# Transposed causal probabilities through two PSUM banks in turn instead of three

**Profile.** One profiled execution on the slowest core, in us unless ns is written; L12 is line 12 of the kernel. 1 busy time (PEld: TensorE's weight loads), 2 busy tenths in 40 slices (PEclk: granted clock), 3 DMA queues, 4 the chain that ended last, 5 costly groups with the idle time before them and its releaser, 6 DMA issues. The chain is left out here.

```text
span 461.0 us, 8220 instructions
## 1 busy us (share of the span) xinstructions
PE 424.5 (92%) x2950; PEld 312.6 (68%) x2958; DVE 335.1 (73%) x671; ACT 262.9 (57%) x608; POOL 219.1 (48%) x203
## 2 busy tenths in 40 slices
PE   7999899787998989999999988887999999999995
PEld 4584577564674568788878864555777777777773
DVE  5866789775434678888988878777866866876862
ACT  2521666322773569999989942227566556655642
POOL 4418999620674297334000007304646655665662
PEclk9999999988899999999999999978999999999999
DMA  7100000000000365200000004200201202200001
GB/s 256 50 1 1 0 3 1 1 1 1 0 0 1 74 156 121 64 1 2 1 4 1 2 2 136 70 1 0 70 5 64 70 1 69 70 0 1 1 0 45
DMA packets 8200, 15.57 MB, mean 34 GB/s; under 512 B 1376, under 2 KB 3936, under 8 KB 8032
## 3 DMA queue, kind: packets, MB, share of 16 engines
q1 hardware_dynamic: 8016, 14.64, 11.0%
q10 hardware_dynamic: 144, 0.41, 0.3%
HBM read 9.80 MB, written 0.52 MB: 22 GB/s over the span
## 5 line engine op out<-in xcount | busy, mean ns | idle before, releaser
L423 POOL TENSOR_TENSOR fal<-probT,fah 128x512 fp32r<-128x512 f32 x64 | 84.6, 1322 | 74.2 <-ACT fah L573 74.2
L527 ACT ACTIVATE probT<-ps,snm 128x512 f32<-128x512 f32 (+3 forms) x128 | 66.4, 530 | 14.2 <-DVE snm L827 14.0
L939 DVE TENSOR_TENSOR probT<-sg,ps 128x512 f32<-128x512 f32 x64 | 43.9, 686 | 36.6 <-ACT sg L582 36.0
L582 ACT ACTIVATE sg<-ps 128x512 f32<-128x512 f32 x64 | 38.0, 595 | 51.0 <-PE ps L259 50.9
L257 PE MATMUL ps<-xnTh,fwh 128*128 128x512 f32 x128 | 54.7, 427 | 3.6 <-DVE probT L941 3.6
L1194 PE MATMUL ps<-khead,reps 96*128 96x368 f32 (+4 forms) x224 | 50.8, 326 | 3.4 <-POOL khead L396 1.0
L827 DVE TENSOR_REDUCE snm<-ps 128x2 f32<-128x512 f32 (+2 forms) x64 | 51.3, 822 | 1.7
L259 PE MATMUL ps<-xnTh,fwl 128*128 128x512 f32 x128 | 51.6, 403 | 0.0
L258 PE MATMUL ps<-xnTl,fwh 128*128 128x512 f32 x128 | 51.4, 402 | 0.0
L322 POOL TENSOR_SCALAR vare<-mv 128x4 f32<-128x4 f32 x12 | 2.8, 229 | 94.9 <-DVE mv L609 94.9
L396 POOL TENSOR_TENSOR khead<-kreps,cst 96x512 fp32r<-96x512 f32 x32 | 32.3, 1038 | 30.5 <-PE ps L1194 21.5
(11 more groups left out here) (208 smaller groups left out, 917.2 us busy)
## 6 DMA issues: line engine op xcount, KB each, us to landing
fw<-in_fgu SPq DMA_DIRECT2D x8, 512.0 KB, 3.7
reps<-qhigh SPq DMA_DIRECT2D x16, 128.0 KB, 2.4
fw<-in_fdn SPq DMA_DIRECT2D x8, 256.0 KB, 3.9
w<-in_w SPq DMA_DIRECT2D x1, 1024.0 KB, 8.7
kreps<-xnTh SPq DMA_DIRECT2D x16, 64.0 KB, 2.1
reps<-qlow SPq DMA_DIRECT2D x8, 128.0 KB, 2.4
wts<-in_wts SPq DMA_DIRECT2D x1, 520.0 KB, 7.0
x<-in_x SPq DMA_DIRECT2D x2, 256.0 KB, 2.9
```

The costliest lines, as they stand in the source:

```text
L423: pool.tensor_tensor(fal[:, k % 2, i], fa[:, k % 2, i], fah[:, k % 2, i].bitcast(F32), ALU.subtract).then_inc(f_al, 1)
L527: last = act.activation(sprob[:, par, j, at:at + w], ps[:, 2 * par + j, at:at + w], ACT.Exp, bias=snm[:, par, m + j:m + j + 1], accum_out= ...
L582: act.activation(sg[:, n_ % 2], ps[:, 2 * (n_ % 2)], ACT.Silu).then_inc(f_s, 1)
L939: link(dve.tensor_tensor(fa[:, k % 2, i], sg[:, n_ % 2], ps[:, 6 + k % 2], ALU.mult))
```

**Old kernel.**

| what | value |
|---|---|
| time, median of 3 runs | 463.24 us (462.94 to 464.87) |
| the profiled execution | 462.98 us, span 461.0 us |
| TensorE matmul (PE) busy | 424.5 us, 92% |
| VectorE (DVE) busy | 335.1 us, 73% |
| ScalarE (ACT) busy | 262.9 us, 57% |
| mean granted TensorE clock | 0.978 of full speed |
| transposes (L1215) | 320 instructions, 44.2 us, 276 ns each |
| copies by VectorE (L837) | 32, median 548 ns |

**Reference program.**

```python
q = (x @ Wq).reshape(b, s, h, hd).transpose(0, 2, 1, 3)   # k, v alike
dist = jnp.clip(jnp.abs(r[None, :] - r[:, None]), 0, CLIP)
a_k = rel_emb[dist]
scores = jnp.einsum('bhqd,bhkd->bhqk', q, k) * a_k
scores = jnp.where(causal, -jnp.inf, scores)
attn = jax.nn.softmax(scores / np.sqrt(hd), axis=-1)
ctx = jnp.einsum('bhqk,bhkd->bhqd', attn, v)
return ctx.transpose(0, 2, 1, 3).reshape(b, s, h * hd) @ Wo + bo
...
x = x + _L0_attn_ref(_layernorm(x, axis=-1), ...)    # layer 0: attention, cross-attention, experts
x = x + _L1_attn_ref(_layernorm(x, axis=-1), ...)    # the part above
x = x + _L1_xattn_ref(...); x = x + _L1_ffn_ref(...)
```

**Patch.** The transposes rotate over banks 4 and 5 instead of 4, 5 and 6; bank 6 is unused in this stage. There are two semaphores for the copies instead of three, and the transposes of unit m wait for the copy of unit m - 2 instead of m - 3. Which engine copies which unit (m % 3) stays, as do the eight places in SBUF and every engine's order.

```diff
-        s_pt = [sem(f"s_pt{i}") for i in range(3)]
+        s_pt = [sem(f"s_pt{i}") for i in range(2)]
...
-                    act.activation(unit(m)[:, 0:w], ps[:, 4 + m % 3, 0:w], ACT.Copy).then_inc(s_pt[m % 3], 1)
+                    act.activation(unit(m)[:, 0:w], ps[:, 4 + m % 2, 0:w], ACT.Copy).then_inc(s_pt[m % 2], 1)
...
-                    dve.tensor_copy(unit(m)[:, 0:w], ps[:, 4 + m % 3, 0:w]).then_inc(s_pt[m % 3], 1)
+                    dve.tensor_copy(unit(m)[:, 0:w], ps[:, 4 + m % 2, 0:w]).then_inc(s_pt[m % 2], 1)
...
-                        if m >= 3:
-                            pe.wait_ge(s_pt[m % 3], m // 3)
+                        if m >= 2:
+                            pe.wait_ge(s_pt[m % 2], m // 2)
                         elif m:
-                            pe.wait_ge(p_low[1], m + 1)
+                            pe.wait_ge(p_low[1], 2)
                         pe.wait_ge(s_e, m + 1)
                         for i in range(UNIT[kind] // P):
-                            last = pe.transpose(ps[:, 4 + m % 3, i * P:(i + 1) * P], sprob[:, par, j, i * P:(i + 1) * P], ident)
+                            last = pe.transpose(ps[:, 4 + m % 2, i * P:(i + 1) * P], sprob[:, par, j, i * P:(i + 1) * P], ident)
                         last.then_inc(s_t, 1)
...
-                        pe.wait_ge(s_pt[m % 3], m // 3 + 1)
+                        pe.wait_ge(s_pt[m % 2], m // 2 + 1)
```

**Predicted.** TensorE was taken to bound the 104 us causal attention. Waits of 0.5 and 0.4 us, 0.9 a repetition, times 8 give 7.2 us; less about 1, +6.3 us on 463.3: 469.5 us, range 466.5 to 473.

**Effect.** Slower: a run takes 1.5% more time than it did.

With two banks the kernel took 470.81 us (median of 4 runs, 469.14 to 472.71), before 464.06 us (median of 4, 462.94 to 464.88): ratio 1.0153, 95% interval 1.0117 to 1.0189. The profiled execution took 469.14 us, with a span of 467.2 us against 461.0.

What follows compares the result with a forecast made beforehand.

Steps and rivals of the forecast that it cites:

- TensorE is the limit, so a new wait is mostly added: Causal attention, 104 us: TensorE is busy 38.89 of 40 us and 42.62 of 45, so new waits mostly add time.
- Ten of the twelve units find their bank free, some by 0.1 to 0.2 us: Transposes in each repetition of about 13.2 us: ten of twelve units need not wait for the copy two units back.
- Unit 0 is 0.5 us late, unit 9 0.4: Transposes of units 0 and 9 wait for VectorE's copies of units 10 and 7: 0.9 us a repetition in sum.
- Times 8: The twelve-unit pattern repeats 8 times in the causal attention, so 0.9 us a repetition makes 7.2 us.
- About 1 us is taken up by waits that TensorE has anyway: TensorE's existing waits, 4.8 us for exponentials and 1.8 + 1.4 for VectorE's copies, absorb about 1 of 7.2 us.
- The strongest way to no loss: Late transposes only use up TensorE's existing waits, 4.8 + 1.8 + 1.4 against 7.2 us: 463.3 us; within 0.5%, chance 0.09.

**Why the prediction was right.**

Forecast: 469.5 us, 466.5 to 473, that is +6.3 us; measured 470.81 against 464.06, +6.75. The main cause of the loss: with two banks, TensorE's transposes of units 0 and 9 of each twelve must wait for VectorE's copies of units 10 and 7, which start late because they stand behind the row maxima of a later group. With the wait of two banks put on those two units alone, and three banks kept, a repetition of twelve units took 14.02 us, as the changed kernel's 14.00; it was 13.17 before. With the wait on the other ten it took 13.17, and with two banks but those two units in the third bank 13.15. The mechanism was the one forecast. That the sum came so near is in part luck: it counted one repetition too many, left out the end of the stage, and took off 1 us for a reason that holds for half of it at most.

- "TensorE is the limit, so a new wait is mostly added": right. Nearly all that the two waits add (0.5 and 0.4 us by the forecast) came through: 0.83 us a repetition. TensorE was granted the full clock from 180 to 270 us in both profiles, all engines' work is the same, and TensorE's idle time ahead of transposes went from 1.0 to 9.0 us.
- "Ten of the twelve units find their bank free, some by 0.1 to 0.2 us": right in the repetition. The waits of those ten units alone left it at 13.17 us, and the kernel at 465.67 against 463.96 us, ratio 1.0023 (0.9993 to 1.0052).
- "Unit 0 is 0.5 us late, unit 9 0.4": right in kind, the first a little large. With the wait on unit 0 alone a repetition took 13.61 us, +0.44; with both 14.02, +0.41 more. The sum is 0.85 there and 0.83 in the changed kernel, not 0.9.
- "Times 8": one too many. The first unit 0 has no unit two back, so there are 15 such waits and not 16; and in the last repetition the wait of unit 9 added nothing (with the wait on units 0 and 9 alone, three banks kept, it took 11.31 us from the last unit 0 to the last transposes, as before). Seven times 0.83 us is 5.8.
- "About 1 us is taken up by waits that TensorE has anyway": near in size by luck, the reason missed. In a repetition 0.83 to 0.85 of the 0.9 us were lost, so 0.05 to 0.07 can have been taken up, about half a microsecond in all. The old waits did shrink (scores for exponentials from 4.8 to 1.7 us), but TensorE's new idle time ahead of transposes, 8.0 us, is more than the stage lost: VectorE's order slips with TensorE's. It waits 15.4 us for scores in 170 to 276 us after, against 9.4 in 170 to 270 before. The copies themselves come later, and the waits for them grow with them (0.64 us at unit 0, against 0.29 when unit 9 is not delayed).
- The end of the stage wasn't in the sum. There no scores are left to run between transposes, and the transposes of unit 8 of the last repetition wait for ScalarE's copy of unit 6, two back:

```profile
274.81 0.55 PE L1215 MATMUL ps<-cst,probT 128*128 128x128 f32 x3 [0.68 <-ACT probT L538]
```

From the last unit 0 to the last transposes it takes 11.72 us after the change and 11.31 before. The kernels with the wait on the other ten units (11.71) and with only units 0 and 9 in the third bank (11.63) lose it too; with the wait on unit 0 alone it is 11.32. So 0.3 to 0.4 us come from a unit other than 0 and 9. With it the sum is 5.8 + 0.4 = 6.2 us.
- The strongest way to no loss, that late transposes only use up existing waits, did not come about: the old waits shrank (those of scores for exponentials from 4.8 to 1.7 us, those of the values for VectorE's copies, 3.2 us, to none of note), and the stage still lost 6.1 us without the clock's share (below).

Between the two profiles the stage is 7.2 us longer, from first transposes to last, and the span only 6.2. The clock accounts for it. After the change it was granted at 0.59 and 0.55 from 167 to 171 us, before at 1.00, and this cost about 1.1 us: the third group's transposes start 4.83 us after the first ones, 3.66 before, and 3.78 in the kernel with three banks and the wait of two, which had the full clock there. Over the whole span the mean granted clock is 0.978 in both profiles, so the rest of the kernel had less of the low clock after the change. Without the 1.1 us the stage lost 6.1 us, against the 6.2 of the sum above. Why the low clock falls in the stage in some executions and not in others, no run here says.

The Trainium skill's page "Perfetto Trace Analysis", section "Optimization Strategy", says that the same gap, repeating on the engine that should be saturated, can mean too little PSUM for the next tile. By that rule, the trace agrees: two gaps in a repetition, 15 in all, and they are gone when those two units have a third bank. The same page's "Matmul Optimizations" asks that all 8 banks be used. The runs narrow this: with three banks and the wait of two, the kernel is as slow as with two, and a third bank given to 2 of 12 units is enough for the repetition. What counts is which copy a unit has to wait for.

**What to carry to other kernels.**

Walk a tighter buffer rotation through the trace unit by unit: for each, set the end of the copy that it newly waits for against the start of the matmuls. The mean copy time (0.55 us) says little; what matters is what stands ahead of the copy in its engine's order. Be slow to take existing waits off the sum where the copying engine itself follows the waiting one: here both slipped together, and hardly any of the loss was taken up. Count the waits at both ends of the pattern, where a unit may have nothing to wait for and another may be late. Compare the granted clock of a stage before comparing its length in two profiles. And where only a few units of a pattern are late, one spare buffer for those can be enough, as it was here.

**What the runs showed of the hardware that was not expected.**

Nothing of the banks themselves: with three banks and the wait of two the kernel took 470.76 us, with two banks 470.81. Added wait instructions on ten of twelve units did not show in a repetition (13.17 us with and without), and the hand-over from the end of VectorE's copy to TensorE's waiting transposes was short: a copy that began at 204.65 and took 0.55 us let them start at 205.25, 0.05 us later.

The granted clock fell in the stage in some executions and not in others. In the profiles of the changed kernel and of those with three banks and the wait on units 0 and 9, or on unit 0 alone, it was at its lower level for 3.4 us just after the first transposes, and their third group came 1.2 us later than before; the other profiles had 1.00 there.
